# Making the fp16 halves of the weights with transfers instead of engine operations, in a four-layer cross-attention kernel

## The chip, the cores and the metric

The kernel runs on all 8 cores of one Trainium2 chip, each core on its own share of the batch; nothing is exchanged between cores. The metric is the device time of the slowest core in microseconds (us). Before the change three runs gave a median of 213.86 us (212.25 to 215.36).

## The reference

The reference applies four layers, one after the other, to 32 sequences of 64 tokens with 256 features (x), with a context of 64 rows of 128 features each:

```python
# layer 0: single-head attention to the projected context, a sigmoid gate, an RMS norm
memory_proj = einsum('bme,de->bmd', memory, W_mem)
fused = x + sigmoid([x, softmax(x @ memory_proj.T / 16) @ memory_proj] @ W_gate.T + b) * context
x = rmsnorm(fused)
# layer 1: causal self-attention of 16 heads with rotary positions, cross-attention, MLP;
# qkv, dense and the MLP exist twice (v_ and l_) and a mask of the tokens chooses
x = x + where(vm, ctx @ v_dense, ctx @ l_dense)
x = x + cross_ctx @ cdense_w
mlp = (silu(h @ gate) * (h @ up)) @ down          # 256 -> 688 -> 256, for v_ and for l_
x = x + where(vm, mlp_v, mlp_l)
# layers 2 and 3, alike: 16 heads of 64 against the context, then a GELU MLP
x = x + tanh(attn_gate) * attention(layernorm(x) @ Wq, context @ Wkv) @ Wo
x = x + tanh(ff_gate) * gelu(layernorm(x) @ W1) @ W2   # 256 -> 1024 -> 256
```

## The kernel before

A core holds 4 sequences, that is 256 tokens, as two tiles (g = 0 and 1) of 128 tokens. There are no loops on the chip: each engine has one list of steps written out by hand, in which the two tiles alternate so that one is on TensorE while the other is in its softmax or norm. The steps are ordered by semaphores, and each engine works its list strictly in order: a step that waits holds up everything behind it.

The large products (the MLP of layer 1; Wq, Wo, W1 and W2 of layers 2 and 3) are computed in fp16 with three terms. Every weight w and every activation is held as a high half hi = fp16(w) and a low half lo = fp16(w - hi), and `mm3` adds hi x lo, hi x hi and lo x hi in fp32. The weights arrive as fp32. They are cut into chunks of 512 columns, 18 for layer 1 and 16 each for layers 2 and 3. For each chunk `w_high` (L1392 on VectorE for layer 1, L1032 on ScalarE for layers 2 and 3) casts it to fp16, and `w_low` (L1617, its subtraction at L1620) on GpSimd subtracts the high half from the fp32 chunk. The halves take as much room as the chunk and are written two chunks (SHIFT) ahead of it, over chunks that are already split. So the chunks wait for one another (`s_high`, `s_split`), and VectorE or ScalarE and GpSimd wait in turn for each other.

The names that matter: `wA` holds layer 1's weights and later those of layer 3, `wB` first the keys' and values' weights (Wkv) of layer 2, then those of layer 3, and beside them the other weights of layer 2. On VectorE `l1_s` (row maxima and shift), `l1_p` (normalising, L1330 to L1334) and `l1_rope` are the self-attention of layer 1, `l1_cs` and `l1_cp` its cross-attention (the same lines), `l1_x3T` (L1284, L1369, L1371) makes the two halves of the MLP's input, `m_s` and `m_p` are the softmax of layers 2 and 3, `m_rows` (L1398), `scaled` (L1403 to L1411) and `m_h` (L1443) their norms and halves. On GpSimd `l1_spread` and `l1_cspread` spread the keys over heads (L316), `m_keys` (L1630) and `m_values` (L1641) do it for layer 3, and `rsqrt` (L1584, L1589) is the norms' root.

All loads are issued by SyncE: at the start everything of layers 0 and 1 and Wkv of layer 2; then, when the products with layer 2's Wkv are done (50 us), Wkv of layer 3 and the four other parts of layer 2; then, when layer 1's MLP is done with `wA` (117 us), the four parts of layer 3, 1 MB each.

## Time and profile before

| | |
|---|---|
| runs | 213.86 us median of 3, 212.25 to 215.36 |
| profiled execution | span 208.9 us on the slowest core (204.8 to 208.9 over the eight); the page gives no other time of it |
| busy | PE 170.0, VectorE (DVE) 139.0, ScalarE (ACT) 114.5, GpSimd (POOL) 110.4 us |
| transfers | 20.3 MB, nearly all on SyncE's queue, a mean of 97 GB/s |
| chain that ended last | PE 43%, DVE 25%, ACT 16%, DMA 5%, issue 5%, POOL 4% |

The span goes from the first to the last instruction. Busy time is not the same as being on the chain that ended last: GpSimd is busy for half of the span and makes 4% of the chain. The three blocks of loads show in the slices of GB/s, each slice being 5.2 us.

### The profile page before, as it was taken

How to read it: one execution, taken by the hardware profiler on the slowest of the kernel's cores; microseconds unless marked ns; L12 is line 12 of the kernel's file. 1: busy time of each engine (PE TensorE's matmuls, PEld its weight loads, DVE VectorE, ACT ScalarE, POOL GpSimd, SP SyncE). 2: the span in 40 equal slices, each digit the busy share in tenths (PEclk: the TensorE clock that was granted, in tenths of full speed). 3: DMA queues.
4: the chain of work that ended last, by engine and by line, in shares of the span. 5: the costliest groups of instructions: out<-in, count | busy, mean ns of one | idle time of the engine just before them, and what ended most of it. 6: DMA issues, size and time to landing. Idle time of an engine off the chain costs nothing.

```text
span 208.9 us, 4593 instructions; the slowest of 8 cores (204.8 to 208.9 us)
## 1 busy us (share of the span) xinstructions
PE 170.0 (81%) x1772; PEld 130.5 (62%) x1772; DVE 139.0 (67%) x281; ACT 114.5 (55%) x342; POOL 110.4 (53%) x104
## 2 busy tenths in 40 slices
PE   0999988969797962899599978887659699889694
PEld 0778866535284530897198766675548488677693
DVE  0053389798887838837775779858784878847641
ACT  2327794268489996667301129664354346783440
POOL 8900367947797469678910149978653663001100
PEclk9999999987999999589999999999988889999999
DMA  6999996000999200000000199400000000000001
GB/s 118 293 338 322 346 343 222 0 0 2 293 285 345 88 0 0 0 3 3 0 0 5 24 300 309 177 3 2 0 0 3 0 3 0 3 0 3 0 3 50
DMA packets 4052, 20.30 MB, mean 97 GB/s; under 512 B 576, under 2 KB 1472, under 8 KB 2112
## 3 DMA queue, kind: packets, MB, share of 16 engines
q1 hardware_dynamic: 4032, 20.02, 30.0%
q8 instruction: 14, 0.23, 0.5%
q14 instruction: 6, 0.05, 0.1%
HBM read 19.75 MB, written 0.26 MB: 96 GB/s over the span
## 4 chain that ended last, share of the span: by engine, by line
PE 43%; DVE 25%; ACT 16%; DMA 5%; issue 5%; POOL 4%; SPq 0%; POOLq 0%; ACTq 0%; DVEq 0%
PE bank_C L363 11%; PE bank_A L363 9%; PE bank_D L363 9%; PE bank_B L363 8%; ACT e L918 5%; DMA wB<-in_w 3%; DVE e L1334 3%; ACT wA L848 3%; DMA cst<-in_constants 2%; DVE pT L1398 2%; POOL stats L1584 2%; ACT km L848 2%; DVE y L1411 2%; DVE k L1371 1%; DVE mx L1316 1%
## 5 line engine op out<-in xcount | busy, mean ns | idle before, releaser
L1620 POOL TENSOR_TENSOR wA<-wA 128x512 f16<-128x512 f32 x34 | 41.6, 1237 | 14.5 <-DVE wA L1394 9.6
L1584 POOL TENSOR_TENSOR stats<-stats,neghalf 128x1 f32<-128x1 f32 x16 | 9.0, 565 | 43.1 <-DVE stats L1204 42.5
L1620 POOL TENSOR_TENSOR wB<-wB 128x512 f16<-128x512 f32 x16 | 19.3, 1234 | 3.2 <-ACT wB L848 3.2
L1394 DVE CAST wA<-wA 128x512 f16<-128x512 f32 x18 | 13.2, 762 | 2.8 <-POOL wA L1620 2.8
L848 ACT ACTIVATE wA<-wA 128x512 f16<-128x512 f32 x16 | 9.8, 630 | 9.4 <-POOL wA L1620 5.6
L1334 DVE TENSOR_TENSOR e<-e,mx 128x512 f32<-128x512 f32 x16 | 14.2, 887 | 0.5
L1589 POOL TENSOR_SCALAR stats<-stats 128x1 f32<-128x1 f32 x8 | 2.4, 302 | 19.7 <-ACT pT L864 19.7
L848 ACT ACTIVATE wB<-wB 128x512 f16<-128x512 f32 x16 | 9.8, 631 | 3.6 <-POOL wB L1620 3.6
L363 PE MATMUL bank_A<-k,wA 128*128 128x128 f16 x96 | 8.1, 266 | 4.2 <-DVE k L1371 4.2
L363 PEld LDWEIGHTS bank_A<-k,wA 128*128 128x128 f16 x96 | 7.8, 123 | 4.5 <-issue 4.5
L1398 DVE TENSOR_SCALAR pT<-x,stats 128x256 f32<-128x256 f32 x8 | 6.5, 810 | 5.3 <-POOL stats L1584 5.3
L1641 POOL TENSOR_TENSOR vm<-wA,cst 128x512 f32<-128x512 f32 x8 | 8.7, 1111 | 1.5 <-PE bank_C L363 1.5
L1443 DVE TENSOR_TENSOR at<-e,at 128x512 f16<-128x512 f32 x8 | 7.2, 926 | 3.0 <-ACT at L1030 3.0
L1630 POOL TENSOR_TENSOR km<-wA,cst 128x1024 f32<-128x1024 f32 x4 | 7.8, 1960 | 2.4 <-PE bank_D L633 1.5
L363 PE MATMUL bank_C<-wA,at 128*128 128x256 f16 (+2 forms) x54 | 8.5, 303 | 0.5 <-ACT at L848 0.3
L363 PE MATMUL bank_D<-wA,k 128*128 128x512 f16 x36 | 8.3, 379 | 0.0
L363 PE MATMUL bank_B<-k,wA 128*128 128x128 f16 x96 | 5.7, 219 | 2.9 <-DVE k L1371 2.9
L923 ACT ACTIVATE e<-e 128x512 f32<-128x512 f32 x8 | 5.1, 635 | 5.3 <-DVE e L1321 5.3
L316 POOL TENSOR_TENSOR k<-kcT,cst 128x1024 f32<-128x1024 f32 x4 | 7.9, 1996 | 0.0
L1254 DVE TENSOR_REDUCE mx<-bank_B 128x1 f32<-128x128 f32 x2 | 0.6, 292 | 11.1 <-PE bank_B L363 11.1
L363 PE MATMUL bank_D<-wA,at 128*128 128x256 f16 (+1 forms) x52 | 7.7, 299 | 0.2 <-ACT at L848 0.2
L363 PE MATMUL bank_B<-wB,at 128*128 128x256 f16 x48 | 6.6, 292 | 1.3 <-DVE at L1443 1.2
(314 smaller groups left out, 498.3 us busy)
## 6 DMA issues: line engine op xcount, KB each, us to landing
wA<-in_w SPq DMA_DIRECT2D x7, 1024.0 KB, 15.3
wB<-in_w SPq DMA_DIRECT2D x6, 1024.0 KB, 12.3
wA<-in_w SPq DMA_DIRECT2D x2, 1536.0 KB, 20.5
wA<-in_w SPq DMA_DIRECT2D x1, 768.0 KB, 15.7
w<-in_w_gate SPq DMA_DIRECT2D x1, 512.0 KB, 5.6
par<-in_params SPq DMA_DIRECT2D x1, 269.0 KB, 6.4
xT<-in_x_T SPq DMA_DIRECT2D x1, 256.0 KB, 4.3
x<-in_x_rows SPq DMA_DIRECT2D x1, 256.0 KB, 6.6
```

Of the source, the lines that this page charges most:

```text
L316: return eng.tensor_tensor(K1[g][:, c], keys, own.unsqueeze(1).unsqueeze(3).broadcast_to(shape), ALU.mult)
L363: last = nc.tensor.matmul(out_ap, lhsT, rhs, start=start and i == 0, stop=stop and i == len(terms) - 1)
L848: return nc.scalar.activation(dst, src, ACT.Copy)
L918: last = nc.scalar.activation(e[c][g][:, own], ps[:, own], ACT.Exp, scale=scale, bias=mx[c][g][:, 2, h:h + 1], accum_out=mx[c][g][:, 1, h: ...
L1334: nc.vector.tensor_tensor(heads(e[c][g][:]), heads(e[c][g][:]), mx[c][g][:, 0, :].unsqueeze(2).broadcast_to([P, NH // NC, S]), ALU.mult).t ...
L1394: nc.vector.tensor_copy(split_parts(n, i)[0], loaded_chunk(n, i)).then_inc(s_high[n], 1)
L1398: nc.vector.tensor_scalar(xn[g], x[g], stats[g][:, 6:7], stats[g][:, 9:10], ALU.subtract, ALU.mult).then_inc(sM[g]["xn"], 1)
L1443: nc.vector.tensor_tensor(lo, e[c][g][:], hi, ALU.subtract).then_inc(sM[g]["h"], 1)
L1584: nc.gpsimd.tensor_tensor(stats[g][:, 9:10], stats[g][:, 8:9], neghalf[:], ALU.pow).then_inc(sems["r"], 1)
L1620: nc.gpsimd.tensor_tensor(lo, loaded_chunk(n, i), hi, ALU.subtract).then_inc(s_split[n], 1)
L1630: nc.gpsimd.tensor_tensor(KM[g][:, c * NJ:(c + 1) * NJ].rearrange("p r b a s -> p (r b) a s"), keys, own, ALU.mult).then_inc(sM[g]["k4"], 1)
L1641: last = nc.gpsimd.tensor_tensor(VM[g][:, b, c * NJ:(c + 1) * NJ, :].rearrange("p r (a d) -> p r a d", a=2), values.unsqueeze(2).broadcast ...
```

## The change

The halves of a weight are made without reading fp32 weights into SBUF. The weights are cut into pieces of 2048 columns (1 MB of fp32; the last of layer 1 has 1024): 5 for layer 1 (4.5 MB), 4 each for layers 2 and 3. For each piece GpSimd issues a transfer `w_cast` that reads fp32 from HBM and writes fp16 into the high half. VectorE's `w_minus` waits for it and writes the negated high half to the place of the low half, 2048 columns of fp16 in one instruction. GpSimd's `w_rest` waits for that and issues a second transfer of the same fp32 piece, which adds it to what stands there, so that w - hi is left. TensorE waits for both transfers of a piece. All 50 casts and 50 subtractions on the engines go. So do SyncE's loads of these weights. The halves lie apart, all high ones and then all low ones, so nothing is shifted and no piece waits for another; layer 2's pieces go to a part of `wB` that is free from the start, layer 3's wait in `w1_free` until layer 1's MLP is done.

```diff
-CHUNK, SHIFT = 512, 2
-W1_SPLIT = W1_CKV + 2 * E
-W1_GU = W1_SPLIT + SHIFT * CHUNK
+W1_GU = W1_CKV + 2 * E
 GU_N = 2 * 2 * KD * 2 * P
...
-W1_PARTS = [(W1_CKV, W1_SPLIT), (W1_QKV, W1_DENSE), (W1_DENSE, W1_CKV)]
-W1_PARTS += [(W1_GU + c * GU_N, W1_GU + (c + 1) * GU_N) for c in range(NI // 2)] + [(W1_DOWN, W1_N)]
-WM_PARTS = [(WM_K, WM_Q), (WM_Q, WM_O), (WM_O, WM_1), (WM_1, WM_2), (WM_2, WM_N)]
+W1_PARTS = [(W1_CKV, W1_GU), (W1_QKV, W1_DENSE), (W1_DENSE, W1_CKV)]
+W1_HALVED = [(a, min(a + GU_N, W1_N)) for a in range(W1_GU, W1_N, GU_N)]
+WM_HALVED = [(WM_Q, WM_O), (WM_O, WM_1), (WM_1, WM_2), (WM_2, WM_N)]
+HALVED = {1: W1_HALVED, 2: WM_HALVED, 3: WM_HALVED}
...
+        halves = {n: w.bitcast(F16).rearrange("p (l c) -> p l c", l=2)
+                  for n, w in ((1, wA[:, W1_GU:W1_N]), (2, wB[:, WM_Q:WM_N]), (3, wA[:, W4:W4 + WM_N - WM_Q]))}
...
-        def high_wait(eng, n, i):
-
-            if n == 1:
-                eng.wait_ge(s_w1[3 + min(i // GU_CHUNKS, NI // 2)], 16)
-            else:
-                eng.wait_ge(s_wm[n - 2][1 + i * CHUNK // (WM_O - WM_Q)], 16)
-            if i >= SHIFT:
-                eng.wait_ge(s_split[n], i - SHIFT + 1)
-            elif n == 2:
-
-                for g in range(NT):
-                    use, v, _, _ = counts[f"v{i}.3", g]
-                    eng.wait_ge(filled[use], v)
+        def halved_part(n, i):
+
+            a, z = (c - HALVED[n][0][0] for c in HALVED[n][i])
+            return halves[n][:, 0, a:z], halves[n][:, 1, a:z]
 
         def split_weight(n, at, size):
 
-            i, a = divmod(at, CHUNK)
-            return [w[:, a:a + size] for w in split_parts(n, i)]
+            return [halves[n][:, l, at:at + size] for l in range(2)]
 
...
-            a, z = WM_PARTS[0]
-            sp.dma_start(WKV[:, a:z], A["w3"][:, a:z]).then_inc(s_wm[1][0], 16)
-            for (a, z), done in zip(WM_PARTS[1:], s_wm[0][1:]):
-                sp.dma_start(wB[:, a:z], A["w2"][:, a:z]).then_inc(done, 16)
-
-            for g in range(NT):
-                n, v, _, _ = counts["down", g]
-                sp.wait_ge(filled[n], v)
-            for (a, z), done in zip(WM_PARTS[1:], s_wm[1][1:]):
-                sp.dma_start(wA[:, W4 + a - WM_Q:W4 + z - WM_Q], A["w3"][:, a:z]).then_inc(done, 16)
+            sp.dma_start(WKV[:, WM_K:WM_Q], A["w3"][:, WM_K:WM_Q]).then_inc(s_kv[1], 16)
...
-                pe.wait_ge(s_split[1], (c + 1) * GU_CHUNKS)
+                pe.wait_ge(s_halved[1][c], 32)
...
-                pe.wait_ge(s_split[n], (until - WM_Q) // CHUNK)
+                for done in s_halved[n][:[z for _, z in WM_HALVED].index(until) + 1]:
+                    pe.wait_ge(done, 32)
...
             l1_cq(1)
-            w_high(2, 0)
             l1_squares(0, 2)
-            w_high(2, 1)
...
-            def w_high(n, i):
-                high_wait(dve, n, i)
-                nc.vector.tensor_copy(split_parts(n, i)[0], loaded_chunk(n, i)).then_inc(s_high[n], 1)
+            def w_minus(n, i):
+
+                dve.wait_ge(s_halved[n][i], 16)
+                hi, lo = halved_part(n, i)
+                nc.vector.tensor_scalar(lo, hi, -1.0, None, ALU.mult).then_inc(s_minus[n], 1)
...
             l1_spread(0)
-            w_high(1, 3)
-            w_high(1, 4)
-            w_high(1, 5)
+            w_minus(1, 0)
             l1_s(0, 0)
             l1_s(0, 1)
             l1_p(0, 0)
+            w_minus(1, 1)
+            w_minus(1, 2)
             l1_rope(1, 0)
             l1_p(0, 1)
             l1_rope(1, 1)
-            w_high(1, 6)
-            w_high(1, 7)
+            w_minus(1, 3)
+            w_minus(1, 4)
             l1_spread(1)
-            w_high(1, 8)
             l1_dense(0)
-            w_high(1, 9)
+            w_minus(2, 0)
+            w_minus(2, 1)
             l1_s(1, 0)
             l1_s(1, 1)
             l1_p(1, 0)
-            w_high(1, 10)
+            w_minus(2, 2)
+            w_minus(2, 3)
             l1_p(1, 1)
-            w_high(1, 11)
-            w_high(1, 12)
             l1_cs(0, 0)
             l1_cs(0, 1)
             l1_cp(0, 0)
-            w_high(1, 13)
             l1_dense(1)
             l1_cp(0, 1)
-            w_high(1, 14)
-            w_high(1, 15)
-            w_high(1, 16)
-            w_high(1, 17)
             l1_cd(0)
             l1_cs(1, 0)
...
             m_p(2, 0, 0)
+            w_minus(3, 0)
             m_s(2, 1, 0)
             m_p(2, 0, 1)
+            w_minus(3, 1)
             m_p(2, 1, 0)
             m_s(2, 1, 1)
             m_at(2, 0, 0)
+            w_minus(3, 2)
+            w_minus(3, 3)
             m_p(2, 1, 1)
             m_at(2, 0, 1)
             m_at(2, 1, 0)
...
-            def w_low(n, i):
-                hi, lo = split_parts(n, i)
-                pool.wait_ge(s_high[n], i + 1)
-                nc.gpsimd.tensor_tensor(lo, loaded_chunk(n, i), hi, ALU.subtract).then_inc(s_split[n], 1)
-
+            def w_cast(n, i):
+
+                a, z = HALVED[n][i]
+                nc.gpsimd.dma_start(halved_part(n, i)[0], A[f"w{n}"][:, a:z]).then_inc(s_halved[n][i], 16)
+
+            def w_rest(n, i):
+
+                a, z = HALVED[n][i]
+                pool.wait_ge(s_minus[n], i + 1)
+                nc.gpsimd.dma_start(halved_part(n, i)[1], A[f"w{n}"][:, a:z], accum_op=ALU.add).then_inc(s_halved[n][i], 16)
+
+            def w1_free():
+                for g in range(NT):
+                    n, v, _, _ = counts["down", g]
+                    pool.wait_ge(filled[n], v)
 
...
             l0_rsqrt(0)
             l1_rsqrt(0, 0)
             l0_rsqrt(1)
-            w_low(1, 0)
+            w_cast(1, 0)
             l1_rsqrt(1, 0)
-            w_low(1, 1)
-            w_low(1, 2)
+            w_cast(1, 1)
+            w_cast(1, 2)
             l1_spread(0)
-            w_low(1, 3)
+            w_rest(1, 0)
+            w_cast(1, 3)
+            w_cast(1, 4)
             l1_cspread(0, 0)
             l1_cspread(0, 1)
-            w_low(1, 4)
-            w_low(1, 5)
-            w_low(1, 6)
+            w_rest(1, 1)
+            w_rest(1, 2)
+            w_cast(2, 0)
+            w_cast(2, 1)
             l1_spread(1)
-            w_low(1, 7)
+            w_rest(1, 3)
+            w_rest(1, 4)
+            w_cast(2, 2)
+            w_cast(2, 3)
             l1_rsqrt(0, 1)
             l1_cspread(1, 0)
-            w_low(1, 8)
-            w_low(1, 9)
             l1_cspread(1, 1)
-            w_low(1, 10)
-            w_low(1, 11)
-            w_low(1, 12)
-            w_low(1, 13)
+            w_rest(2, 0)
+            w_rest(2, 1)
...
+            w1_free()
+            w_cast(3, 0)
+            w_cast(3, 1)
+            w_cast(3, 2)
+            w_cast(3, 3)
             m_keys(0, 0)
-            w_low(3, 0)
             m_keys(0, 1)
             m_keys(1, 0)
             m_keys(1, 1)
+            w_rest(3, 0)
+            w_rest(3, 1)
             m_values(0, 0)
-            w_low(3, 1)
             m_values(1, 0)
-            w_low(3, 2)
```

The change moves instructions. On VectorE, at the second tile's self-attention of layer 1 (mx_1, e_1 are that tile's), before:

```order
L1345 SCALAR_TENSOR_TENSOR x<-bank_C,shares,x 128x256 [waits filled_C0]
L1347 SCALAR_TENSOR_TENSOR x<-bank_C,shares,x 128x256 [waits b0_res]
L1394 CAST wA<-wA 128x512 [waits weights_split_1,load_w1_5]
L1316 TENSOR_REDUCE mx_1<-bank_D 128x8 [waits filled_D1]
L1321 TENSOR_TENSOR e_1<-bank_D,mx_1 128x512 [waits second1_max]
L1316 TENSOR_REDUCE mx_1<-bank_B 128x8 [waits filled_B1]
L1319 TENSOR_SCALAR mx_1<-mx_1 128x8 [waits second1_max]
L1330 TENSOR_REDUCE mx_1<-e_1 128x8 [waits second1_exp]
L1332 RECIPROCAL mx_1<-mx_1 128x8 [waits second1_sum]
L1334 TENSOR_TENSOR e_1<-e_1,mx_1 128x512 [waits second1_rinv]
L1394 CAST wA<-wA 128x512 [waits weights_split_1,load_w1_5]
L1332 RECIPROCAL mx_1<-mx_1 128x8 [waits drained_B1]
```

and now, where L1329 is the negation `w_minus`, L1249 to L1267 are L1316 to L1334 of before, and `halved_w2_i` counts the transfers of layer 2's piece i:

```order
L1329 TENSOR_SCALAR wB<-wB 128x2048 [waits halved_w2_0]
L1329 TENSOR_SCALAR wB<-wB 128x2048 [waits halved_w2_1]
L1249 TENSOR_REDUCE mx_1<-bank_D 128x8 [waits filled_D1]
L1254 TENSOR_TENSOR e_1<-bank_D,mx_1 128x512 [waits second1_max]
L1249 TENSOR_REDUCE mx_1<-bank_B 128x8 [waits filled_B1]
L1252 TENSOR_SCALAR mx_1<-mx_1 128x8 [waits second1_max]
L1263 TENSOR_REDUCE mx_1<-e_1 128x8 [waits second1_exp]
L1265 RECIPROCAL mx_1<-mx_1 128x8 [waits second1_sum]
L1267 TENSOR_TENSOR e_1<-e_1,mx_1 128x512 [waits second1_rinv]
L1329 TENSOR_SCALAR wB<-wB 128x2048 [waits halved_w2_2]
L1329 TENSOR_SCALAR wB<-wB 128x2048 [waits halved_w2_3]
L1265 RECIPROCAL mx_1<-mx_1 128x8 [waits drained_B1]
```

Four negations of layer 2 stand around this softmax in the place of casts of layer 1, two of them ahead of it and two between its normalisings, and each waits for its casting transfer. On GpSimd, from the first weight step of the program on, before:

```order
L1620 TENSOR_TENSOR wA<-wA 128x512 [waits weights_high_1]
L1589 TENSOR_SCALAR stats<-stats 128x1 [waits b1_ms]
L1584 TENSOR_TENSOR stats<-stats,neghalf 128x1 [waits b1_eps]
L1620 TENSOR_TENSOR wA<-wA 128x512 [waits weights_high_1] x2
L316 TENSOR_TENSOR k_0<-kT,cst 128x1024 [waits drained_A0]
L1620 TENSOR_TENSOR wA<-wA 128x512 [waits weights_high_1]
L316 TENSOR_TENSOR k_0<-kcT,cst 128x1024 [waits filled_A0,drained_A0]
L316 TENSOR_TENSOR k_0<-kcT,cst 128x1024 [waits filled_D0,drained_A0]
L1620 TENSOR_TENSOR wA<-wA 128x512 [waits weights_high_1] x3
L316 TENSOR_TENSOR k_1<-kT,cst 128x1024 [waits drained_B1]
L1620 TENSOR_TENSOR wA<-wA 128x512 [waits weights_high_1]
```

and now (L1550 is the casting transfer `w_cast`, L1556 the adding one `w_rest`, L293 is L316 of before):

```order
L1550 DMA wA<-in_w 128x2048
L1519 TENSOR_SCALAR stats<-stats 128x1 [waits b1_ms]
L1514 TENSOR_TENSOR stats<-stats,neghalf 128x1 [waits b1_eps]
L1550 DMA wA<-in_w 128x2048 x2
L293 TENSOR_TENSOR k_0<-kT,cst 128x1024 [waits drained_A0]
L1556 DMA wA<-in_w 128x2048 [waits minus_w1]
L1550 DMA wA<-in_w 128x2048
L1550 DMA wA<-in_w 128x1024
L293 TENSOR_TENSOR k_0<-kcT,cst 128x1024 [waits filled_A0,drained_A0]
L293 TENSOR_TENSOR k_0<-kcT,cst 128x1024 [waits filled_D0,drained_A0]
L1556 DMA wA<-in_w 128x2048 [waits minus_w1] x2
L1550 DMA wB<-in_w 128x2048 x2
```

The first casting transfer stands where the first subtraction stood, and nine more of either kind follow between the spreads of keys, up to the first two of layer 2. The other two casts of layer 2 come after the next spread and two more adding transfers; the four adding ones of layer 2 follow at the end of the cross-attention's spreads. The four casts of layer 3 stand behind the root of layer 2's first norm of tile 1 and ahead of `m_keys`.

## Rows read from the trace of the kernel before

**Rows 1.** The page: busy times, and slices of clock and DMA over the span; columns as labelled.

```profile
PE 170.0 (81%) x1772; PEld 130.5 (62%) x1772; DVE 139.0 (67%) x281; ACT 114.5 (55%) x342; POOL 110.4 (53%) x104
...
GB/s 118 293 338 322 346 343 222 0 0 2 293 285 345 88 0 0 0 3 3 0 0 5 24 300 309 177 3 2 0 0 3 0 3 0 3 0 3 0 3 50
...
PE 43%; DVE 25%; ACT 16%; DMA 5%; issue 5%; POOL 4%; SPq 0%; POOLq 0%; ACTq 0%; DVEq 0%
...
L1620 POOL TENSOR_TENSOR wA<-wA 128x512 f16<-128x512 f32 x34 | 41.6, 1237 | 14.5 <-DVE wA L1394 9.6
```

**Rows 2.** The chain of waits in order of time: start us, us, what.

```profile
77.25 0.52 ACT wB L848
...
81.42 1.35 DVE k L1369
82.79 1.53 DVE k L1371
...
101.91 1.35 DVE k L1369
103.29 1.53 DVE k L1371
```

**Rows 3.** Timeline of VectorE: start, us, engine, line, op, out<-in; in brackets idle before.

```profile
11.75 0.23 DVE L1234 TENSOR_SCALAR of_l<-of_v 128x256 f16<-128x256 f16 x1
...
26.50 0.42 DVE L1394 CAST wA<-wA 128x512 f16<-128x512 f32 x1
...
37.96 2.12 DVE L1394 CAST wA<-wA 128x512 f16<-128x512 f32 x1 [1.12 <-POOL wA L1620]
40.00 0.68 DVE L1316 TENSOR_REDUCE mx<-bank_A 128x8 f32<-128x512 f32 x1
...
53.86 0.48 DVE L1347 SCALAR_TENSOR_TENSOR x<-bank_C,shares,x 128x256 f32<-128x256 f32 x1
...
61.16 0.20 DVE L1332 RECIPROCAL mx<-mx 128x8 f32<-128x8 f32 x1 [0.47 <-ACT e L918]
...
65.07 0.69 DVE L1316 TENSOR_REDUCE mx<-bank_D 128x8 f32<-128x512 f32 x1 [0.44 <-PE bank_D L532]
```

**Rows 4.** Timeline of GpSimd, the places where the new transfers are issued.

```profile
27.61 1.16 POOL L1620 TENSOR_TENSOR wA<-wA 128x512 f16<-128x512 f32 x1
...
119.25 0.55 POOL L1584 TENSOR_TENSOR stats<-stats,neghalf 128x1 f32<-128x1 f32 x1 [12.04 <-DVE stats L1204]
```

**Rows 5.** Windows: us, busy of PE, PEld, DVE, ACT, POOL, clock, DMA share, GB/s.

```profile
20.00:30.00 10.00, 10.00 (x55) 8.03 (x55) 5.70 (x15) 8.40 (x22) 3.98 (x8) 1.00 1.01 346
```

**Rows 6.** Tile wB in 45 to 70 us: its 1 MB transfers, ns min/median/max of the issue.

```profile
L347 SPq DMA_DIRECT2D wB<-in_w x4: 425/452/1857, 50.4 to 53.3; - x4
...
DMA to landing us min/median/max: 6.8/14.1/16.8
```

**Rows 7.** Timeline of VectorE, late: operations beside GpSimd's subtractions, then without them.

```profile
137.31 0.20 DVE L1332 RECIPROCAL mx<-mx 128x8 f32<-128x8 f32 x1 [2.29 <-ACT e L918]
...
148.77 1.24 DVE L1398 TENSOR_SCALAR pT<-x,stats 128x256 f32<-128x256 f32 x1 [0.66 <-POOL stats L1584]
...
151.37 0.92 DVE L1409 CAST y<-y 128x256 f16<-128x256 f32 x1
152.32 1.25 DVE L1411 TENSOR_TENSOR y<-y 128x256 f16<-128x256 f32 x1
...
162.74 1.64 DVE L1443 TENSOR_TENSOR at<-e,at 128x512 f16<-128x512 f32 x1
...
190.66 0.41 DVE L1398 TENSOR_SCALAR pT<-x,stats 128x256 f32<-128x256 f32 x1 [0.66 <-POOL stats L1584]
...
192.43 0.29 DVE L1409 CAST y<-y 128x256 f16<-128x256 f32 x1
192.76 0.43 DVE L1411 TENSOR_TENSOR y<-y 128x256 f16<-128x256 f32 x1
...
200.76 0.69 DVE L1443 TENSOR_TENSOR at<-e,at 128x512 f16<-128x512 f32 x1 [1.60 <-ACT at L1030]
```

102 lines of the change are left out of this document (13 added, 89 removed).

## The prediction

> **What bounds the kernel now.** Read the page first: TensorE is busy for 81% of the span, yet makes only 43% of the chain that ended last; VectorE makes 25%, ScalarE 16% and GpSimd 4%, though it is busy for 110 us [rows 1]. So the two tiles hand work from engine to engine, and the weight work of GpSimd is cheap where it stands. What it costs is seen next, in the chain and in VectorE's timeline. A cast of 128x512 takes 0.42 us alone and 2.12 us beside a GpSimd operation [rows 3]; the halves of the MLP's input, L1369 and L1371, take 1.35 and 1.53 us on the chain, twice [rows 2]. Late in the kernel L1398 takes 1.24 us beside a subtraction and 0.41 us without one, L1443 1.64 and 0.69 [rows 7]. An operation of VectorE whose inputs lie in SBUF is stretched to the end of GpSimd's. That goes with the change.
>
> Then the transfers. At 20 to 30 us their engines are busy all the time (share 1.01) and move 346 GB/s, which is 3.0 us for 1 MB [rows 5]. The first of layer 2's 1 MB transfers landed 6.8 us after its issue, the slowest after 16.8 us [rows 6]. They now bring each weight once, in three blocks with long idle stretches between them [rows 1]. The change brings each of these weights twice: 25 MB in place of 12.5.
>
> **What it takes away.** (a) Up to the MLP: one cast on ScalarE, 0.52 us; L1369 falls from 1.35 to about 0.42 (the lone cast of the same size), L1371 from 1.53 to about 0.69 (L1443 alone, same size) [rows 2, 3, 7]. Together 2.3 us. (b) In the second tile's MLP the same two lines, 1.75 us [rows 2]. (c) In layer 2's second half GpSimd's subtractions stand beside chain work: two L1398 (1.24 to 0.41), a cast and a subtraction of L1409 and L1411 (0.92 to 0.29, 1.25 to 0.43) and an L1443 (1.64 to 0.69) [rows 7]. That is 0.83 + 0.63 + 0.82 + 0.82 + 0.95 = 4.05 us. (d) At the first scores of layer 1 VectorE waits for a cast and a subtraction until 40.0 us [rows 3]; it would be free 2.2 us sooner, but what follows makes this worthless unless the transfers are quick. The other removed casts fill gaps. The subtractions' share of GpSimd frees an engine that is waited for little, and I cost it at nothing.
>
> **What it adds.** First, 13 negations. A fp16 operation of 256 columns took 0.23 us [rows 3]. From there to 2048 columns I take 0.8 us; the upper end is 2.3 us, by the 0.27 us per 256 columns between L1411's 0.43 us and L1443's 0.69 [rows 7]. Two of layer 3's stand inside layer 2's softmax, which VectorE sets: 1.6 us. The other two fall into an idle stretch of 2.29 us ahead of 137.3 us [rows 7], if their transfers have landed. These are issued behind the root at 119.25 us [rows 4], so the fourth lands by about 119.8 + 6.8 + 3 x 3.2 = 136.2 us: just covered.
>
> Second, the issue of 25 transfers on GpSimd. The trace shows none there; the lower bound is SyncE's 0.43 us for one [rows 6], the upper SyncE's longest, 1.86. I take 1 us. It lies beside other work, and the transfers are asked for sooner than they can be moved.
>
> Third, and this decides, **the wait of VectorE for layer 2's casts**. The first casting transfer takes the place of the subtraction at 27.61 us [rows 4] and lands at 27.6 + 6.8 = 34.4 us. The negation of layer 2's last piece stands ahead of the last normalising of tile 1 (61.16 us before, [rows 3]). Ahead of it in GpSimd's queue, that piece included, stand 8.5 MB of casts and 4.5 MB of adding transfers, and SyncE's Wkv of layer 3 comes in between: 14 MB, of which the first has landed. I take 3.2 us for each MB, between 3.0 at 346 GB/s [rows 5] and 3.3 ((53.3 + 16.8 - 56.8) / 4, from layer 2's block, [rows 6]). 34.4 + 13 x 3.2 = 76.0 us. With the negation, 0.8, a reciprocal and a multiply, 0.9, the cross-attention's first maximum starts at 77.7 us and not at 65.07 [rows 3]: **12.6 us later**. The work between it and the MLP's input is a chain over VectorE, TensorE and ScalarE in which I find only the removed cast to shorten it. The queue is never empty in between: GpSimd waits for negations, but has given out some 3 MB ahead each time. The negations of layer 2's first two pieces, at 54 us [rows 3], are late too, which lies inside the same delay. After it, layer 1's MLP finds all its halves (last transfer near 70 us); layer 2's adding transfers are issued behind 77 us and land by about 93, 30 us ahead of their use. Layer 3's land by about 137 + 4 x 3.2 + 3.6 = 153 us, used at 166.
>
> **The sum**, against the profiled span of 208.9 us: +12.6 - 2.3 - 1.75 - 4.05 + 1.6 = +6.1. The median of the runs lies 4.96 us above that span, for work outside it and for other executions; I leave this as it is: 213.86 + 6.1 = **220.0 us**, 3% slower.
>
> The price of an adding transfer is the least known. The trace shows plain copies alone: 3.2 us per MB is the lower end if reading bounds; below that it could be 1.6, half, if the bytes written bound, since half as many are. Above, I take twice, 6.4.
>
> **The rivals.**
> 1. *Adding transfers at half the rate* (each reads its fp32 piece and its fp16 destination). 4.5 MB stand ahead of the last negation: 4.5 x 3.2 = 14.4 us more, 234.4 us. For it: the engines are at a share of 1.01 already, so any second reading costs [rows 5]. The Trainium skill (Collectives: The Full Stack, on the bandwidth ceiling) says that an add inside a transfer needs two source reads on one ring and comes out at half the rate of a copy; by that the sum would be 234.4. No run here shows it yet.
> 2. *Both kinds at half the rate.* 13 x 3.2 = 41.6 us more ahead of the last negation, and 12.8 in layer 2's softmax for layer 3's casts: 274 us.
> 3. *Casts cheaper, adds plain.* If the 1.01 counts bytes read and written together, a cast moves 1.5 for a copy's 2, or 2.4 us: 7.5 x 0.8 = 6 us less, 214.0 us, no change.
> 4. *The other side: the wait never forms.* If both kinds move at the rate of what they write, a piece takes about 1.6 us, and the last cast lands at 34.4 + 13 x 1.6 = 55 us, ahead of its negation. Then (a) to (d) are all that is left: -2.3 - 1.75 - 4.05 - 2.2 + 1.6 = -8.7, or 205.2 us. It decides from 2.0 us per MB on ((60.4 - 34.4) / 13); below about 2.4 the kernel is faster by 2%. For it: nothing in the rows excludes it, as these engines may be bound by either side; against it: reading bytes from HBM is not less than before.
>
> That the change does not do what it says can be left out, as the order of instructions shows the negations where it puts them. The Trainium skill (SBUF — State Buffer, on who interferes with whom) also says that GpSimd's making of descriptors for its transfers can be held up by VectorE's fast operations; by it each issue could wait one VectorE operation, which a queue 3 MB deep absorbs.
>
> **The numbers.** Forecast 0.33; rival 1 0.22 (with rates between it and the forecast); rival 2 0.07; rival 3 0.18; rival 4 0.20. A measurement of this kernel can tell about 2%, that is 209.6 and 218.1 us. Faster by more: 0.21 (rival 4 and the rim of 3). Within: 0.21 (the rest of 3 and the quick rim of the forecast). Slower: 0.58. The forecast's own range is 215 to 226 us (3.0 to 3.3 us per MB, negations at 0.8 or 2.3 us). The range for 8 in 10 reaches over rivals 1, 3 and most of 4: 206 to 238 us; it leaves out rival 2 and the fastest rim.
>
> **What would show it.** Right: VectorE's longest wait is for a transfer into wB, ahead of L1263 or L1265, with the DMA share near 1 from 30 to 75 us; the cross-attention's first maximum near 78 us; L1302 near 0.42 and L1304 near 0.7 us; negations of 0.8 us; layer 2's softmax with little wait for wA. Wrong: the last cast of layer 2 landing before 61 us (rival 4), or after 85 (rivals 1, 2); the wait moved to TensorE, at the MLP or at layer 3's Wq, which would mean adding transfers that are slow where casts are not; or issues on GpSimd of several us each, so that the queue runs empty and GpSimd's roots come late.

## The result: 17.9 us slower, forecast 6.1

The changed kernel takes 231.27 us (median of 4 runs, 230.79 to 232.39), the kernel before in the same series 213.41: a ratio of 1.088, interval 1.084 to 1.093. Slower, as forecast, and inside the range, but three times as much slower as the sum had it. Some executions of a kernel run in a slower state, at a lower granted clock; ratios leave these out, medians do not. The page of the changed kernel, its slowest core:

```profile
span 229.5 us, 4498 instructions; the slowest of 8 cores (217.7 to 229.5 us)
...
PE 175.3 (76%) x1772; PEld 134.1 (58%) x1772; DVE 129.1 (56%) x276; ACT 97.3 (42%) x310; POOL 66.9 (29%) x80
...
PEclk9999999999766759999999998897976999999999
DMA  6996059999999999300000019929293000000001
...
q0 software_dynamic: 3744, 13.11, 39.7%
...
HBM read 32.86 MB, written 0.26 MB: 144 GB/s over the span
...
PE 44%; DVE 20%; DMA 14%; ACT 12%; POOL 4%; issue 3%; SPq 0%; POOLq 0%
```

GpSimd's busy time fell from 110 to 67 us and VectorE's from 139 to 129 [rows 1]. DMA's share of the chain rose from 5 to 14%. The transfer engines are now busy in slices 7 to 16 without a break (34 to 92 us), and the granted clock falls to 7, 6 and 5 tenths in slices 11 to 15, behind a wait of TensorE.

The forecast wait is there. First the waits that VectorE's negations ended with, and GpSimd's behind them (total us, number, longest), then VectorE's timeline (start, us, engine, line, op; in brackets the idle time before). L1329 is the negation:

```profile
DVE wB L1329 <- DMA wB<-in_w: 20.6, 4, 10.6
POOL wB L1556 <- DVE wB L1329: 19.4, 4, 8.4
```

```profile
36.58 0.68 DVE L1329 TENSOR_SCALAR wA<-wA 128x2048 f16<-128x2048 f16 x1
40.42 3.03 DVE L1252 TENSOR_SCALAR mx<-mx 128x8 f32<-128x8 f32 x1
...
65.19 0.69 DVE L1329 TENSOR_SCALAR wB<-wB 128x2048 f16<-128x2048 f16 x1 [10.60 <-DMA wB<-in_w]
68.36 0.69 DVE L1329 TENSOR_SCALAR wB<-wB 128x2048 f16<-128x2048 f16 x1 [2.48 <-DMA wB<-in_w]
...
77.64 0.69 DVE L1329 TENSOR_SCALAR wB<-wB 128x2048 f16<-128x2048 f16 x1 [4.91 <-DMA wB<-in_w]
80.93 0.69 DVE L1329 TENSOR_SCALAR wB<-wB 128x2048 f16<-128x2048 f16 x1 [2.60 <-DMA wB<-in_w]
...
85.65 0.69 DVE L1249 TENSOR_REDUCE mx<-bank_D 128x8 f32<-128x512 f32 x1 [3.19 <-PE bank_D L500]
...
101.00 0.43 DVE L1302 CAST k<-y 128x512 f16<-128x512 f32 x1
101.46 0.69 DVE L1304 TENSOR_TENSOR k<-y,k 128x512 f16<-128x512 f32 x1
```

The casts land at 65.2, 68.4, 77.6 and 80.9 us; between the first two lies 1 MB of casts, 3.2 us. Between the second and the third lie one cast and the adding transfers of 1.5 MB, 9.28 us: (9.28 - 3.2) / 1.5 = 4.05 us for 1 MB that is added. The first maximum of cross-attention starts at 85.65 and not at 65.07 [rows 3]. Its scores come late from TensorE, which first waited for VectorE's L1267 and then ran at half the clock (0.50 from 82.7 to 87 us; the same four score matmuls took 1.08 us before):

```profile
82.61 1.09 PE L451 MATMUL bank_B<-cst,e 128*128 128x128 f32 x4 [5.46 <-DVE e L1267]
83.62 1.98 PE L500 MATMUL bank_D<-k,y 128*64 128x512 f32 x4
```

What the forecast did not have stands in layer 2. There GpSimd spreads layer 3's keys (km) and values (vm) into block form. First its rows, then VectorE's, both of the changed kernel on core 1:

```profile
134.37 2.23 POOL L1550 DMA_DIRECT2D wA<-in_w  x4
136.59 3.78 POOL L1570 TENSOR_TENSOR km<-wA,cst 128x1024 f32<-128x1024 f32 x2
147.00 4.19 POOL L1570 TENSOR_TENSOR km<-wA,cst 128x1024 f32<-128x1024 f32 x2 [6.63 <-PE bank_D L602]
151.14 1.83 POOL L1556 DMA_DIRECT2D wA<-in_w  x2
152.62 2.41 POOL L1581 TENSOR_TENSOR vm<-wA,cst 128x512 f32<-128x512 f32 x2
...
163.45 1.77 POOL L1556 DMA_DIRECT2D wA<-in_w  x2
...
165.23 4.55 POOL L1581 TENSOR_TENSOR vm<-wA,cst 128x512 f32<-128x512 f32 x4
```

```profile
136.98 3.55 DVE L1344 CAST y<-y 128x256 f16<-128x256 f32 x1
...
148.45 0.99 DVE L1267 TENSOR_TENSOR e<-e,mx 128x512 f32<-128x512 f32 x1
149.36 2.38 DVE L1329 TENSOR_SCALAR wA<-wA 128x2048 f16<-128x2048 f16 x1
...
152.61 2.98 DVE L1267 TENSOR_TENSOR e<-e,mx 128x512 f32<-128x512 f32 x1
...
165.83 4.10 DVE L1333 TENSOR_SCALAR pT<-x,stats 128x256 f32<-128x256 f32 x1 [1.23 <-POOL stats L1514]
```

The cast of y ends at 140.5, with the second of two km spreads (140.4); L1267 at 155.6, with the second vm (155.0); L1333 at 169.9, with the fourth vm (169.8). Each is held over a whole run of spreads (a run: spreads with no idle time between them). Not every operation is: row maxima and sums (TENSOR_REDUCE) keep their 0.7 us beside them. The same lines before took 1.03, at most 1.7, and 1.12 us:

```profile
122.36 1.03 DVE L1409 CAST y<-y 128x256 f16<-128x256 f32 x1
...
142.51 1.12 DVE L1398 TENSOR_SCALAR pT<-x,stats 128x256 f32<-128x256 f32 x1 [0.66 <-POOL stats L1584]
```

A first hint is that each of the three runs stands directly behind DMA issues (the third with the norm's root, L1514, between), and the run at 147.0 does not: there L1267 got in at the end of its first spread.

A second hint lies on the other cores of this execution. L1333 took 4.10 us on five of them and 1.13 us on cores 2, 3 and 7. On core 2:

```profile
159.64 1.76 POOL L1556 DMA_DIRECT2D wA<-in_w  x2
161.37 0.61 POOL L1514 TENSOR_TENSOR stats<-stats,neghalf 128x1 f32<-128x1 f32 x1
161.91 4.18 POOL L1581 TENSOR_TENSOR vm<-wA,cst 128x512 f32<-128x512 f32 x4
162.02 1.13 DVE L1333 TENSOR_SCALAR pT<-x,stats 128x256 f32<-128x256 f32 x1 [0.73 <-POOL stats L1514]
```

The root can start there only 0.12 us before the issues end at 161.40; on core 1 it could start 0.62 us before they end, and took 1.11 us instead of 0.61. So on core 1 the root and its four spreads stood ready behind the issues, on core 2 hardly.

**Where the 20.6 us of the span went** (slowest core against slowest core): the first maximum of cross-attention +20.6; up to the MLP's halves -2.8; tile 1's MLP start -3.2; layer 2 up to its scaling L1333 +11.7; from there to the end -5.7. The medians differ by 2.7 us less than these spans: they lie 4.5 us above the profiled span before and 1.8 us above it now.

### The profile page after: what moved, and what is told of

Read it like the earlier page. It is cut to its first block, busy times and chain, and to the rows that moved or that the text cites. A ratio compares the mean times of both kernels' runs of the same rounds, so it can differ in the third digit from the quotient of the medians.

```text
span 229.5 us, 4498 instructions; the slowest of 8 cores (217.7 to 229.5 us)
## 1 busy us (share of the span) xinstructions
PE 175.3 (76%) x1772; PEld 134.1 (58%) x1772; DVE 129.1 (56%) x276; ACT 97.3 (42%) x310; POOL 66.9 (29%) x80
## 3 DMA queue, kind: packets, MB, share of 16 engines
q0 software_dynamic: 3744, 13.11, 39.7%
HBM read 32.86 MB, written 0.26 MB: 144 GB/s over the span
## 4 chain that ended last, share of the span: by engine, by line
PE 44%; DVE 20%; DMA 14%; ACT 12%; POOL 4%; issue 3%; SPq 0%; POOLq 0%
DMA wB<-in_w 12%; PE bank_C L331 10%; PE bank_D L331 9%; PE bank_B L331 8%; PE bank_A L331 8%; ACT e L887 4%; DVE e L1267 4%; DMA cst<-in_constants 2%; DVE pT L1333 2%; DVE y L1344 2%; DVE mx L1249 2%; ACT km L817 2%; DVE wA L1329 2%; DVE mx L1252 1%; ACT wA L817 1%
## 5 line engine op out<-in xcount | busy, mean ns | idle before, releaser
L1514 POOL TENSOR_TENSOR stats<-stats,neghalf 128x1 f32<-128x1 f32 x16 | 9.5, 595 | 61.5 <-DVE stats L1137 60.8
L1329 DVE TENSOR_SCALAR wB<-wB 128x2048 f16<-128x2048 f16 x4 | 2.8, 694 | 20.6 <-DMA wB<-in_w 20.6
L1267 DVE TENSOR_TENSOR e<-e,mx 128x512 f32<-128x512 f32 x16 | 13.7, 853 | 0.5
L1333 DVE TENSOR_SCALAR pT<-x,stats 128x256 f32<-128x256 f32 x8 | 7.0, 875 | 5.9 <-POOL stats L1514 5.9
L451 PE MATMUL bank_B<-cst,e 128*128 128x128 f32 x20 | 3.6, 309 | 8.7 <-DVE e L1267 8.7
L1556 POOL DMA_DIRECT2D wA<-in_w x9 | 8.2, 1000 | 4.5 <-DVE wA L1329 4.5
L1556 POOL DMA_DIRECT2D wB<-in_w x4 | 3.6, 890 | 19.4 <-DVE wB L1329 19.4
L331 PEld LDWEIGHTS bank_A<-cT,wB 128*128 128x128 f32 x24 | 4.8, 285 | 6.8 <-issue 6.8
L331 PE MATMUL bank_A<-cT,wB 128*128 128x128 f32 x24 | 5.0, 378 | 4.9 <-DMA wB<-in_w 4.9
L1329 DVE TENSOR_SCALAR wA<-wA 128x2048 f16<-128x2048 f16 (+1 forms) x9 | 8.1, 913 | 1.2 <-DMA wA<-in_w 1.1
L451 PEld LDWEIGHTS bank_B<-cst,e 128*128 128x128 f32 x20 | 2.4, 156 | 10.4 <-issue 10.4
L331 PE MATMUL bank_A<-y,wB 128*128 128x128 f16 x72 | 5.2, 237 | 3.7 <-DVE y L1346 3.7
L293 POOL TENSOR_TENSOR k<-kcT,cst 128x1024 f32<-128x1024 f32 x4 | 7.9, 2080 | 0.0
L331 PE MATMUL bank_A<-k,wA 128*128 128x128 f16 x96 | 5.7, 219 | 2.6 <-DVE k L1304 2.6
```

Of the source, the lines that this page charges most:

```text
L293: return eng.tensor_tensor(K1[g][:, c], keys, own.unsqueeze(1).unsqueeze(3).broadcast_to(shape), ALU.mult)
L331: last = nc.tensor.matmul(out_ap, lhsT, rhs, start=start and i == 0, stop=stop and i == len(terms) - 1)
L451: last = nc.tensor.transpose(ps[:, j * P:(j + 1) * P], e[c][g][:, j * P:(j + 1) * P], ident)
L1267: nc.vector.tensor_tensor(heads(e[c][g][:]), heads(e[c][g][:]), mx[c][g][:, 0, :].unsqueeze(2).broadcast_to([P, NH // NC, S]), ALU.mult).t ...
L1329: nc.vector.tensor_scalar(lo, hi, -1.0, None, ALU.mult).then_inc(s_minus[n], 1)
L1333: nc.vector.tensor_scalar(xn[g], x[g], stats[g][:, 6:7], stats[g][:, 9:10], ALU.subtract, ALU.mult).then_inc(sM[g]["xn"], 1)
```

## The experiments

Functions are named as in the program: w_cast, w_minus and w_rest are the three steps of a piece (layer, piece), l1_ layer 1's steps, m_keys and m_values layer 3's spreads. An order is a list of calls on one engine. Line numbers shift by some 30 between versions; tile names tell the steps. All ratios are to the kernel before, in the same series. Differences between two versions are of medians, in part from different series; the kernel before had medians of 213.4 to 214.8 us in them, so about 1 us of such a difference tells nothing.

**1. Negations of layer 2 later.**

```diff
 # VectorE
-w_minus(2, 0); w_minus(2, 1)      # ahead of l1_s(1, 0)
-w_minus(2, 2); w_minus(2, 3)      # ahead of l1_p(1, 1)
 l1_x3T(0)
+w_minus(2, 0) to w_minus(2, 3)
 l1_cs(1, 1)
 # GpSimd: w_rest(2, 0) to (2, 3) behind l1_rsqrt(0, 2)
```

> The changed kernel with layer 2's four negations moved on VectorE from around tile 1's softmax to behind the MLP's input of tile 0, and layer 2's four adding transfers moved behind the two roots they stood ahead of. Theory A (VectorE stands still for layer 2's casts, in order, and what is behind it pays): no wait of VectorE for wB over 1 us, the cross-attention's first maximum near 63 to 66 us in place of 85.65, the two halves of the MLP's input done near 82 us, and the time 12 to 17 us lower, 214 to 219 us. Rival B (the queue as such costs: TensorE would wait for layer 2's halves instead, since their last adding transfer now lands later): TensorE waits for wB at layer 2's queries, near 117 us, and the time stays above 224 us.

Measured: 223.22 us, ratio 1.047 (1.039 to 1.054), 8 us less. The negations wait no more (four in 2.53 us at 88.4). But the first maximum starts at 71.76 us, not at 63 to 66, because TensorE, which works in order, waits for SyncE's load of layer 3's keys and values:

```profile
61.34 2.05 PE L331 MATMUL bank_A<-cT,wB 128*128 128x128 f32 x8 [4.71 <-DMA wB<-in_w]
```

Before, the same eight matmuls start at 56.94 us, after 1.08 us of waiting, and take 1.13 us. Behind the longer wait they run at the lower of the clock's two levels (granted clock 0.50 from 61.4 to 66 us; in the kernel before 1.00 from 57 to 59.5). The changed kernel has this second wait too (4.90 us at 61.24), under the one on VectorE.

The 8 us are not all that the wait on VectorE cost. The halves of tile 0's MLP come at 87.33 us instead of 101.00, 13.7 us sooner. But tile 1's come 22.1 us behind tile 0's, where the changed kernel needs 17.3: the four negations now stand ahead of tile 1's softmax, TensorE waits for it (1.96 and 0.87 us) and runs on at clock 0.50. That gives 4.8 us back. Experiment 9 tests it.

**2. The adding transfers as plain casts** (the low halves then hold the high ones, and w - hi is left out).

```diff
-dma_start(low half, weights, accum_op=ALU.add)
+dma_start(low half, weights)
```

> The changed kernel with the adding transfers made plain casting ones (the low half then holds the high one, and the terms with it are wrong). Theory A1 (adding costs more than casting, 4.0 us per MB against 3.2): the gap between the landings of the second and the third cast of layer 2, which holds 1.5 MB of second transfers and one cast, falls from 9.3 us to 7.9 us at 3.2 us per MB, the last cast lands near 77.5 us in place of 80.9, and the time falls by 3 to 4 us. Rival A2 (a second transfer costs what a cast costs and the longer gap has another cause, such as the queue running empty): the gap stays at 9 us or more and so does the time.

Measured: 225.84 us in one run, 5.4 less than the changed kernel, expected 3 to 4. The casts land at 64.71, 67.83, 75.56 and 79.14; the gap with 2.5 MB in it is 7.73 us, 3.09 us for each MB, where the changed kernel needs 9.28. Adding costs about 4.05 against 3.1: a third more. That is far from the doubling of rival 1. The rest of the gain has another source in part: two plain issues took GpSimd 1.12 us where two adding ones took 1.77, the root no longer stood behind them, and L1333 took 1.12 to 1.13 us on all eight cores. The cast of y, behind casting transfers alone, was still held for 3.53 to 3.54 us on all eight, so adding is not needed for the hold.

**3. One pair of key spreads ahead of layer 3's casts.**

```diff
 # GpSimd
+m_keys(0, 0)
 w1_free(); w_cast(3, 0) to w_cast(3, 3)
-m_keys(0, 0)
 m_keys(0, 1)
```

> The changed kernel with the first spread of layer 3's keys (m_keys(0, 0)) moved ahead of layer 3's four casting transfers on GpSimd, as before the change. Theory C (the issue of four transfers shifts the spreads so that two stand back to back when VectorE's cast L1344 comes, and it waits for both): that cast falls from 3.56 us to about 1.0 on every core and the time falls by 2 to 4 us. Rival D (VectorE is held by GpSimd's spreads wherever they stand): the cast gets short but another operation of the same softmax is stretched by as much, and the time changes by less than 1.5 us.

Measured: 232.66 us, ratio 1.091 (1.083 to 1.098). The cast of y took 1.03 us again, but now L1252, beside m_keys(0, 1), took 1.60 us and L1267, beside m_keys(1, 0), 2.41. Each was held to the end of one spread, and only the first of these spreads follows the issues. No run of spreads stands there any more, so this tells nothing of the hold over a run; the time did not fall, as rival D had it.

**4. Both remedies: experiment 1, and layer 3's spreads on ScalarE.**

```diff
-nc.gpsimd.tensor_tensor(KM[...], keys.broadcast, own, ALU.mult)         # one for both halves
+nc.scalar.activation(KM half a, keys, ACT.Copy, scale=own column a)     # for a in 0, 1
 # and so for m_values; on ScalarE all keys stand behind m_pv(2, 1, 1), values behind each GELU pair
```

> e1_late_minus with layer 3's eight spreads of keys and values moved from GpSimd to ScalarE, behind its last copy of layer 2's attention and between its gelus, two or four scaled copies each. If layer 2's stage loses its time to VectorE being held by GpSimd's spreads (theory C): no VectorE operation of layer 2 over 1.3 us, the stage from layer 2's first query to layer 3's first query near 46 us in place of 56 (49 before the change), and the time 6 to 9 us below e1_late_minus, near 208 us. Rival E (ScalarE becomes what is waited for): VectorE and TensorE wait for ScalarE's gelus instead and the time is within 2 us of e1_late_minus.

Measured: 211.92 us, ratio 0.995 (0.990 to 1.000): 11.3 us below experiment 1, more than the 6 to 9 expected. No VectorE operation in layer 2 takes over 0.73 us.

**5. The second remedy alone.**

> The changed kernel with only the spreads moved to ScalarE; VectorE still negates layer 2's halves where the change put it. If the two losses add up (VectorE's wait for layer 2's casts in layer 1, and VectorE held behind GpSimd's back-to-back spreads in layer 2): 231.3 - 11.3 = 220 us, 218.5 to 221.5. If the second only shows once the first is gone (or the other way round): outside of that, 224 or more, or 217 or less. L1344's cast 0.3, L1333's scaling 0.4 us; VectorE's wait for wB at 65 still over 8 us.

Measured: 220.50 us (219.31 to 222.49), 10.8 us less than the changed kernel. The two losses add up: 8.0 + 10.8 = 18.8, and experiment 4 gained 19.4.

**6. The same move in the kernel before.**

> The kernel before, with layer 3's spreads of keys and values moved from GpSimd to ScalarE as scaled copies, the same move that e4 made on top of the change. Theory C (before, the casts and subtractions between GpSimd's spreads keep VectorE from being held, so the move gives nothing there, and ScalarE, which still has the casts, pays 11.6 us of new work partly on the path): 213 to 217 us. Rival D (the move is good in any kernel, the gain of e4 over e1 is not a fault of the change): 209 to 211 us.

Measured: 210.54 us (209.47 to 211.16), beside 214.76 for the kernel before in that series, whose 7 runs spread from 210.2 to 225.0. No loss, and a gain between nothing (against 210.2) and 4 us (against the median): rival D's number, but how much of experiment 4's gain is to be had without the change stays open.

**7. and 8. The load that TensorE waits for.** First layer 2's casts, then also layer 1's last adding transfers, are issued behind it:

```diff
 # GpSimd, in the kernel of experiment 4                # then, in that of experiment 9
-w_cast(2, 0); w_cast(2, 1)
 l1_spread(1)
 w_rest(1, 3); w_rest(1, 4)                             # these two moved as well
-w_cast(2, 2); w_cast(2, 3)
 l1_rsqrt(0, 1); l1_cspread(1, 0); l1_cspread(1, 1)
+w_cast(2, 0) to w_cast(2, 3)                           # behind w_rest(1, 3), w_rest(1, 4)
```

> The kernel of e4_late_act with layer 2's four casts moved on GpSimd behind all of layer 1's spreads and layer 1's last adding transfers, so that SyncE's load of layer 3's keys and values (issued 49.1, landed about 60.5 in e4, TensorE waiting 5.4 us for it) does not share the transfer engines with them. Theory A (what e1 and e4 still lose in layer 1 is this shared load and the low TensorE clock behind the wait): the load lands by 57, TensorE's wait for wB falls to under 2 us, the first matmuls behind it take 1.1 to 1.7 us instead of 2.05, the MLP's fp16 halves of tile 0 come at 82 to 84 instead of 86.9, and the time is 207 to 209.5 us (e4: 211.9). Rival B (the load is slow by its own small rows or by layer 1's adding transfers, the casts do not matter): the wait stays over 4 us and the time stays at 211 to 213.

> The kernel of e8_idle with layer 1's last two adding transfers (1.5 MB) also moved behind the spreads, so that they and layer 2's casts are issued at about 60, after SyncE's load of layer 3's keys and values (issued at 50.5; landed at 61.4 in e5 and e8, at 56.8 before). Theory A (the load is slow because GpSimd's queue shares the transfer engines with it, and what shares in e5 and e8 are layer 1's adding transfers): it lands by 58, TensorE's wait for wB falls from 5.0 to under 2 us, and 3 to 4 us are gained: 200.5 to 202.5 us. Theory B (the adding transfers issued at 46, still in flight, are enough to hold it): lands at 60 or later, 203.5 to 205.5 us.

Measured: 211.20 us (211.92 without the move), and 205.20, ratio 0.963 (0.957 to 0.970), against 204.78 without (experiment 9). The load, issued at 50.4 to 50.9 us, still took 10.8 to 11 us (6.8 before, from the same time), and TensorE waited 5.0 and 4.5 us. My theory fell both times: neither set of transfers holds the load. Two adding transfers issued at 46 us remained ahead; moving these was not tried, so what holds the load stays open.

**9. Negations where VectorE is idle.**

```diff
 # VectorE, in the kernel of experiment 7
 l1_x3T(0)
-w_minus(2, 0) to w_minus(2, 3)
 l1_cs(1, 1); l1_cp(1, 0); l1_cp(1, 1); l1_gu(0, 0)
+w_minus(2, 0) to w_minus(2, 3)
 ...
-w_minus(3, 3)
 m_p(2, 1, 1); m_at(2, 0, 1); m_at(2, 1, 0)
+w_minus(3, 3)
```

> The kernel of e5_loads_first, with layer 2's four negations put where VectorE is idle (behind the MLP's first half, before l1_cd of tile 1, where it waited 4.9 us) instead of ahead of tile 1's cross-attention softmax, and the last negation of layer 3 two steps later (it waited 3.9 us in e4). Expected 2 to 4 us under e5: 2.5 us of negations and the low clock of TensorE behind them (PE at 95.8 took 4.5 for 40 matmuls, at full clock 2.4) go, and up to 3.9 us of the last negation's wait: 204 to 207 us. If those lie beside other work: equal to e5 within 1 us.

Measured: 204.78 us (203.53 to 205.49), 6.4 us below experiment 7, more than I expected, and the fastest version. The four negations stand at 94.75 us beside TensorE's 48 matmuls of the MLP, so TensorE neither waits for a softmax nor loses its clock: 48 such matmuls take 2.84 us at clock 1.00 where they took 4.93 in experiment 7, and tile 1's halves come 17.3 us behind tile 0's, in experiment 7 22.2. So some 5 of the 6.4 us come from the four negations; added to experiment 1's 8 us, they put the wait on VectorE at an estimated 13 us.

**10. A short break between the spreads.** A memset of 128x1 behind each.

> The changed kernel with one small memset (128x1) on GpSimd behind each of layer 3's spreads, so that no two spreads stand back to back. If VectorE is shut out as long as GpSimd's spreads follow each other without a break and gets in at any break: L1344's cast falls from 3.55 to under 2.2 us, L1333's scaling from 4.1 to under 1.7, no VectorE operation of layer 2 above 2.3 us, and the time falls from 231.3 by 3 to 6 us, to 225 to 228. If a break of 0.1 us is not enough: durations as in the changed kernel, 230 to 232.

Measured: 234.29 us, ratio 1.101 (1.095 to 1.106), above even the 230 to 232 of the second case. The timeline of GpSimd, then of VectorE:

```profile
167.89 1.18 POOL L1515 TENSOR_TENSOR stats<-stats,neghalf 128x1 f32<-128x1 f32 x1
168.42 1.65 POOL L1583 TENSOR_TENSOR vm<-wA,cst 128x512 f32<-128x512 f32 x1
169.41 0.70 POOL L1587 MEMSET gap<- 128x1 f32 x1
...
172.49 0.83 POOL L1587 MEMSET gap<- 128x1 f32 x1
```

```profile
169.10 4.20 DVE L1334 TENSOR_SCALAR pT<-x,stats 128x256 f32<-128x256 f32 x1 [1.30 <-POOL stats L1515]
```

VectorE is held until the last of them, on all eight cores. So another small operation between the spreads, which leaves GpSimd no idle time, is not a break. Whether the spreads' being back to back is enough for the hold was left to experiment 12.

**11. TensorE's order.** Tile 0's cross-attention scores ahead of tile 1's second transposition.

```diff
 # TensorE, in the changed kernel
 l1_pT(1, 0)
-l1_pT(1, 1)
 l1_cs(0, 0); l1_cs(0, 1)
+l1_pT(1, 1)
```

> The changed kernel with one move on TensorE: tile 0's two cross-attention score groups stand ahead of tile 1's second transposition of probabilities (L451), which in the changed kernel waited 5.5 us for VectorE's L1267 behind the last negation. Theory A (the order on TensorE added about 3 us to VectorE's wait: the scores then lay ready only at 85.6, 3.2 us after VectorE was free): VectorE's first maximum of cross-attention starts at 82.4 to 83, the idle time of 3.2 us ahead of it is gone, and 1.5 to 3.5 us are gained: 228 to 230 us. Rival B (the transposition is then late itself, and its readers give the time back): 230.5 to 232.5 us.

Measured: 231.81 us, ratio 1.089 (1.082 to 1.096). The first maximum starts at 83.95 us without idle time ahead of it, but the last cast of layer 2 landed 1.6 us later on that core and the MLP's halves start at 101.57 (101.00). Counted from that landing the move gave 1.0 us at that place; the time did not fall.

**12. Issues and spreads apart.** The theory now: VectorE is held over a run of spreads only if the run stands directly behind GpSimd's own DMA issues.

```diff
 # GpSimd, in the changed kernel
-w1_free(); w_cast(3, 0) to w_cast(3, 3)
-m_keys(0, 0); m_keys(0, 1); m_keys(1, 0); m_keys(1, 1)
-w_rest(3, 0); w_rest(3, 1)
-m_values(0, 0); m_values(1, 0)
-w_rest(3, 2); w_rest(3, 3)
-m_rsqrt(2, 0, 1); m_values(1, 1); m_values(0, 1); m_rsqrt(2, 1, 1)
+m_keys(0, 0); m_keys(0, 1)
+w1_free(); w_cast(3, 0) to w_cast(3, 3)
+m_keys(1, 0); m_keys(1, 1); m_values(0, 0)
+w_rest(3, 0); w_rest(3, 1)
+m_values(1, 0)
+m_rsqrt(2, 0, 1); m_values(1, 1); m_values(0, 1); m_rsqrt(2, 1, 1)
+w_rest(3, 2); w_rest(3, 3)
```

> The changed kernel with GpSimd's order changed for layer 3 so that no spread follows a DMA issue without idle time between: keys (0,0) and (0,1) ahead of the four casts, the adding transfers behind value spreads after which GpSimd idles, the last two behind all spreads. The spreads still follow each other back to back. Theory E (VectorE is held over a whole run of spreads only where the run follows GpSimd's DMA issues directly; else it gets in at the next boundary): L1344's cast 1.0 to 1.1 us (3.55 in the changed kernel), L1333's scaling at most 1.2 (4.10), no VectorE operation of layer 2 over 1.9 us; time 222 to 227 us (231.3 in the changed kernel, whose layer 2 lost 11.7 us). Theory C (back-to-back spreads hold it, the issues do not matter): L1333 still at 4.1, L1344 or its neighbours still near 3; 229 to 232 us.

Measured: 225.28 us, ratio 1.060 (1.051 to 1.069), 6.0 us less. The spreads of core 1, then its VectorE:

```profile
136.15 3.79 POOL L1570 TENSOR_TENSOR km<-wA,cst 128x1024 f32<-128x1024 f32 x2 [1.54 <-PE bank_D L602]
...
163.06 4.12 POOL L1581 TENSOR_TENSOR vm<-wA,cst 128x512 f32<-128x512 f32 x4
```

```profile
137.16 1.03 DVE L1344 CAST y<-y 128x256 f16<-128x256 f32 x1
138.22 2.00 DVE L1346 TENSOR_TENSOR y<-y 128x256 f16<-128x256 f32 x1
...
163.12 1.12 DVE L1333 TENSOR_SCALAR pT<-x,stats 128x256 f32<-128x256 f32 x1 [0.67 <-POOL stats L1514]
```

The same two and the same four spreads stand back to back, and VectorE gets in at the first boundary. On the keys that saves little, since the next operation, L1346, is then held over the second spread: cast and subtraction together take 3.06 us, 4.01 in the changed kernel. On all eight cores the longest is 2.4 us (my 1.9 was a little low).

It could still be the moment at which VectorE's operation comes, and not the issue. The tiny L1252 of layer 1 settles this. In the changed kernel it starts 1.14 us into a run of two spreads that stands right behind an issue, and takes 3.03 us (at 40.42, above). In experiment 1, on core 2, it starts 1.08 us into such a run, but between GpSimd's last issue and this run lie the norm's root and 0.16 us of idle time. First GpSimd's rows in the changed kernel, then the rows of experiment 1:

```profile
38.19 1.42 POOL L1550 DMA_DIRECT2D wA<-in_w  x2
39.28 4.13 POOL L293 TENSOR_TENSOR k<-kcT,cst 128x1024 f32<-128x1024 f32 x2
```

```profile
53.61 1.79 POOL L1550 DMA_DIRECT2D wB<-in_w  x2
56.32 3.77 POOL L293 TENSOR_TENSOR k<-kcT,cst 128x1024 f32<-128x1024 f32 x2
57.40 0.84 DVE L1252 TENSOR_SCALAR mx<-mx 128x8 f32<-128x8 f32 x1
```

It is held to the first boundary, 0.84 us.

**13. The reverse, in the kernel before:** layer 3's weight loads, plain fp32 copies, issued by GpSimd ahead of m_keys(0, 0) instead of by SyncE.

> The kernel before with one thing of the change and nothing else: layer 3's four weight loads (plain fp32 copies, no cast, no add) are issued by GpSimd directly ahead of keys (0,0) instead of by SyncE. Theory E: VectorE's cast of y in layer 2's first softmax (1.03 us before) is held over the spread, 1.9 us or more, since the spread now follows issues; and if the run of spreads goes on, 3 to 3.6 us. Theory C: 1.0 to 1.1 us as before, since a subtraction still waits behind the first spread. The time: the issues cost GpSimd about 2.2 to 3 us and the loads land some 3 us later than before: 213 to 217 us under either.

Measured: 215.41 us, ratio 1.011 (0.997 to 1.025). The cast of y is held on all eight cores for 1.91 to 1.92 us (1.03 before). The spread and the cast, and the spread before (its cast at 122.36, above):

```profile
117.10 2.38 POOL L1649 DMA_DIRECT2D wA<-in_w  x4
119.50 1.91 POOL L1625 TENSOR_TENSOR km<-wA,cst 128x1024 f32<-128x1024 f32 x1
```

```profile
119.64 1.92 DVE L1404 CAST y<-y 128x256 f16<-128x256 f32 x1
```

```profile
121.34 1.89 POOL L1630 TENSOR_TENSOR km<-wA,cst 128x1024 f32<-128x1024 f32 x1 [1.54 <-PE bank_D L633]
```

This does not show what it was built for. The cast ends 0.15 us behind the end of its spread here, and 0.16 us behind it before. It is longer only because it begins 0.14 us into the spread instead of 1.02. No second spread follows at once, so a hold to the first boundary gives the same 1.92 us. Whether plain transfers, issued by GpSimd, also make VectorE wait over a whole run stays open.

**14. to 16. Value spreads back on GpSimd,** in the version of experiment 9; in the third of these runs layer 3's second adding transfer also stands behind them.

> The kernel of e8_idle (204.8 us) with layer 3's value spreads back on GpSimd, placed as theory E asks (behind idle time, not behind an issue; layer 3's last two adding transfers after all of them), the key spreads stay on ScalarE. In e8 the chain that ended last held 3.2 us of ScalarE's value spreads. Theory E: no VectorE operation of layer 2 over 1.9 us, ScalarE's 3.2 us leave the chain: 201 to 204 us. Theory C: the four back-to-back value spreads hold L1333's scaling for 4 us again: 206 to 209 us.

> The kernel of e8_idle once more, on the chip of the next run, so that the two are compared and the ratio to the kernel before gets an interval: 203.5 to 206 us.

> The kernel of e14_values_pool with one more adding transfer (layer 3's second) moved behind all value spreads, so that on every core at least 2 us of idle time lie between GpSimd's last DMA issue and its first value spread. In e14 four cores (spans 199.1 to 200.9) had this idle time and no VectorE operation over 1.4 us, four (205.4 to 209.0) did not, and held one for 2.94 us. Theory E: no VectorE operation of layer 2 over 1.9 us on any core, spans of 198 to 202 on all cores, 200 to 203 us. If the difference between e14's cores had another cause: some cores stay at 205 to 209 and the time at 207 to 210.

Measured: 209.73 us, ratio 0.987 (0.978 to 0.996); experiment 9's version again 205.83, ratio 0.967 (0.956 to 0.978); and 208.32, ratio 0.977 (0.964 to 0.989). In 14 the cores fell into two groups. On four, 0.38 to 0.40 us of idle time lay between the last issue and the value spreads; no VectorE operation took over 1.4 us, and their spans are 199 to 201 us. On the other four a cast landed later, the negation and the issue behind it came later too, the spreads stood right behind the issue, VectorE was held for 2.94 us, and the spans are 205 to 209. How much of that is the late cast and how much the hold, this run does not tell. In 16 no core has an operation over 1.6 us, as expected, but the time stayed 2.5 us above that of experiment 9's version in the same series: on cores 1 and 7 (spans 207.0 and 205.4, the others 200 to 203) the negations of layer 3 waited for their casts, on core 1:

```profile
133.06 1.31 DVE L1343 TENSOR_SCALAR wA<-wA 128x2048 f16<-128x2048 f16 x1 [2.47 <-DMA wA<-in_w]
```

On core 0 the same negation stood at 129.83 and did not wait. This looks like the first fault, a negation in VectorE's order ahead of its transfer, in another place; that it explains the longer spans of these two cores was not tested. Going by the time, the spreads stay on ScalarE.

## Why the prediction was right in direction and short in size

- **The wait of VectorE for layer 2's casts: right in place and kind, too small.** First maximum 77.7 forecast, 85.65 measured. The first piece of the term that failed is "3.2 us for each MB": casts took 3.2 and 3.3, adding transfers 4.05, and the last cast landed at 80.9 instead of 76.0. The second is the work between it and the maximum, costed at 1.7 us and measured at 4.7: TensorE's scores stand in order behind a transposition that waits for the same VectorE, and ran at the lower clock, so that VectorE was idle for 3.2 us. In the changed kernel this wait covers one of TensorE's for SyncE's load, which the prediction did not have; without the first the maximum still starts 6.7 us later than before (experiment 1).
- **Negations at 0.8 us: right** where they stand alone (0.68 to 0.69), up to 2.4 us beside a spread. **Issues at 1 us: right in size** (0.54 to 1.25), but priced as if only their own time counted.
- **(a) and (b): right in kind.** L1302 and L1304 take 0.43 and 0.69; -2.8 and -3.2 us for the two tiles, against -2.3 and -1.75. The second is nearly twice the forecast, and what else went there was not looked for.
- **Layer 2: the step that failed most.** "The subtractions' share of GpSimd frees an engine that is waited for little, and I cost it at nothing", and +1.6 us for two negations; measured +11.7. The prediction knew that VectorE is stretched beside GpSimd, but used it only for the subtractions that go, and not for the spreads that stay and now follow issues. The issues of the new transfers took the place of subtractions ahead of the spreads, and there VectorE was held for up to 4.1 us. Experiment 12 shows the cause by taking the issues away from the spreads, which gives back 6.0 us; experiment 5, which takes away the spreads and all, gives 10.8. The reverse, issues put into the kernel before, showed nothing (experiment 13). The rest of the 11.7 us is not shown piece by piece. (c) lies in the last stretch, which gave -5.7 us against its -4.05; I have not taken that stretch apart.
- **Rival 1** gives 234.4 us and stands nearest to the result, by another mechanism: at 4.05 us for 1 MB its 4.5 MB cost 3.8 us and not 14.4. The Trainium skill (Collectives: The Full Stack, on the bandwidth ceiling) puts an adding transfer at half the rate of a copy; for these transfers from HBM into SBUF the measurement decides: 0.77 of the rate. Its near number is luck: the wait in layer 1 and the hold in layer 2, neither of them its mechanism, add up to about the same.
- **Rivals 2 and 4** fell with the landing of the last cast (forecast 76.0, rival 4 below 61, measured 80.9), rival 3 with the gap of 3.2 us between two casts.

On the hold itself the Trainium skill (SBUF — State Buffer, on who interferes with whom) says that where VectorE in its two-port mode and GpSimd want the shared pair of ports, the one that issues first has it for its whole instruction and the other is blocked. The rows with idle time ahead of the spreads agree: 1.03 and 1.12 us, to the next boundary. Behind a DMA issue they go further: 3.55 us over two spreads, 4.10 over four. I have no row that shows what GpSimd holds there; that the writing of descriptors goes on behind the visible issue would fit, and was not tested by itself.

## What to carry to other kernels

Work taken off an engine is worth nothing by its busy time, but what takes its place in that engine's order can cost much: give the new transfers their own rows in each queue, and ask what stands right behind them. Put no instruction that waits for a transfer into the order of an engine that sets the pace until the transfer is surely in, and then where the engine is idle anyway. With both done, the spreads on ScalarE and layer 2's casts issued later, the same change turns from +8.8% to -3.3% (interval -4.4 to -2.2, experiment 15). Not all of that need be the change's: the fair comparison is with the kernel before with the same move of the spreads, 204.78 us against 210.54 in one series, 2.7% less.

## What was not expected of the hardware

- GpSimd's tensor operations directly behind its own DMA issues shut VectorE out until the end of their whole run: 3.55 us (two), 4.10 us (four); with idle time ahead of such runs 1.03 and 1.12 us; 0.38 us of it was enough in experiment 14, and 0.16 us, with the root behind it, in experiment 1. It holds a tiny operation as well: L1252, 128x8, took 3.03 us (40.42 us above), and 0.17 us free of it.
- A memset of 128x1 between them (0.10 us where nothing holds it) does not let VectorE in.
- Issuing one 128x2048 transfer took GpSimd 0.53 to 0.79 us when casting (experiment 2) and 0.86 to 1.23 us when adding (the changed kernel).
- From HBM with eight cores at it, 1 MB of fp32 read took 3.1 to 3.3 us when cast to fp16, and 4.05 us when added to fp16 in SBUF.
- The page counts bytes written for the queue of GpSimd: 13.11 MB there, with 32.86 MB read from HBM.
